# Splitting the value weighing into four VectorE operations and moving the index copy from GpSimd to ScalarE in a graph attention kernel

**Profile.** The page is one execution under the profiler, slowest core; times in us unless marked ns, Lnnn a source line. Parts: engine busy times, 40 slices in busy tenths (PEclk is TensorE's granted clock), DMA queues, the critical chain, the costliest instruction groups (busy, mean ns, idle before and its releaser), DMA issues.

```text
span 5732.0 us, 109329 instructions
## 1 busy us (share of the span) xinstructions
PE 4695.1 (82%) x21799; PEld 3488.3 (61%) x21800; DVE 4035.9 (70%) x7800; ACT 2555.1 (45%) x6983; POOL 3213.7 (56%) x3264
## 2 busy tenths in 40 slices
PE   5979999988879799988999788899899983229990
PEld 3467777777744677777777446777677762217660
DVE  4568888777878688788888787788787878800008
ACT  0155655555610565565555115555565653302210
POOL 2167777777711777777777117777777761140004
PEclk9999999999989899999999899999999995559995
DMA  5477777777733777777777338777777763321214
GB/s 156 146 227 231 231 230 228 230 227 229 227 115 133 233 229 229 229 232 231 230 228 218 116 131 244 229 228 232 229 229 229 231 201 110 113 92 60 90 50 132
DMA packets 555951, 1091.15 MB, mean 190 GB/s; under 512 B 92317, under 2 KB 353869, under 8 KB 555872
## 3 DMA queue, kind: packets, MB, share of 16 engines
q0 software_dynamic: 246976, 814.13, 47.3%
q1 hardware_dynamic: 301696, 269.65, 15.7%
q10 hardware_dynamic: 7200, 6.56, 0.3%
HBM read 969.02 MB, written 122.43 MB: 190 GB/s over the span
## 4 chain that ended last, share of the span: by engine, by line
POOL 39%; issue 26%; PE 16%; DVE 13%; DMA 3%; POOLq 1%; DVEq 1%; ACT 1%; SPq 0%; ACTq 0%
POOL s_ring L869 37%; PE psQ L1047 4%; PE psQ L608 4%; PE psT L622 2%; PE psA L622 2%; DMA s_ring<-kv_dram,s_idxb 2%; PE psA L1131 2%; PE psQ L1075 1%; DVE s_ring L1371 1%; DVE s_ring L1372 1%; DVE s_W L1334 1%; DVE s_zr L1335 1%; DVE s_W L1331 1%; DVE s_W L1330 1%; DVE s_W L1329 1%
## 5 line engine op out<-in xcount | busy, mean ns | idle before, releaser
L869 POOL DMA_INDIRECT s_ring<-kv_dram,s_idxb x2640 | 2872.6, 1088 | 902.4 <-issue 768.1
L1075 PE MATMUL psQ<-s_qring,s_OH 128*128 128x264 f32 x5280 | 1508.0, 412 | 163.0 <-DVE s_prod L1422 143.4
L1131 PE MATMUL psA<-s_W,s_G 128*128 128x272 f32 x5280 | 1509.7, 412 | 96.8 <-DVE psA L1506 92.2
L1416 DVE TENSOR_TENSOR s_prod<-psQ,s_ring 128x1024 f32<-128x1024 f32 x660 | 806.8, 1222 | 687.7 <-DMA s_ring<-kv_dram,s_idxb 490.0
L1075 PEld LDWEIGHTS psQ<-s_qring,s_OH 128*128 128x128 f32 x5280 | 963.2, 197 | 337.6 <-issue 189.7
L1131 PEld LDWEIGHTS psA<-s_W,s_G 128*128 128x128 f32 x5280 | 917.6, 194 | 243.8 <-issue 135.9
L916 ACT ACTIVATE s_G<-s_iota_r,s_ndl 128x128 f32<-128x128 f32 x2640 | 882.3, 392 | 12.9 <-PE psA L1055 10.7
L1431 DVE TENSOR_REDUCE s_alpha<-s_prod 128x32 f32<-128x1056 f32 x660 | 827.1, 1253 | 23.8 <-DVE s_prod L1422 0.3
L969 ACT ACTIVATE s_acc<-psA x1320 | 517.7, 392 | 726.2 <-PE psA L1118 703.6
L1495 DVE TENSOR_TENSOR s_W<-s_ring,s_PP 128x1024 f32<-128x1024 f32 x660 | 806.5, 1222 | 36.9 <-PE psA L1131 15.0
L931 ACT ACTIVATE s_OH<-psG 128x512 f32<-128x512 f32 x660 | 394.0, 597 | 611.1 <-PE psG L1064 609.5
(11 more groups left out here) (235 smaller groups left out, 4477.7 us busy)
## 6 DMA issues: line engine op xcount, KB each, us to landing
s_qring<-qx_dram SPq DMA_DIRECT2D x1320, 132.0 KB
s_ring<-kv_dram,s_idxb POOLq DMA_INDIRECT x2640
qx_dram<-s_ring POOLq DMA_DIRECT2D x75, 521.0 KB, 4.3
kv_dram<-s_ring POOLq DMA_DIRECT2D x75, 512.0 KB, 3.2
s_G<-qx_dram SPq DMA_DIRECT2D x75, 257.0 KB, 2.8
s_res<-res_dram SPq DMA_DIRECT2D x165, 64.5 KB
slots_dram<-s_prod POOLq DMA_DIRECT2D x16, 512.0 KB, 9.6
s_ring<-in_w SPq DMA_DIRECT2D x16, 512.0 KB, 4.6
```

Source lines behind the costliest of these rows:

```text
L869: pool.indirect_dma_start(kv[:, an.r, t, :], None, kv_dram, bass.IndirectOffsetOnAxis(ap=idxb[:, an.r, t:t + 1], axis=0)).then_inc(kv_in[a ...
L1075: last = pe.matmul(psQ[:, j, 0:QW], OH[:, j, :], qring[:, 2 * x.i + h, :], start=True, stop=True)
L1131: last = pe.matmul(here, G[:, q.r, q.i * J + j, :], W[:, q.half, j, :, :].rearrange("p h w -> p (h w)"), start=False, stop=True, skip_grou ...
L1416: dve.tensor_tensor(prod[:, :, :, 0:HD], split(psQ[:, :, 0:D]), split(kv[:, x.r, x.tiles, 0:D]), ALU.mult).then_inc(s["k_used"], 1)
```

**Old kernel.**

| | before |
|---|---|
| median of three runs | 5718.53 us |
| the profiled execution: its own time | 5733.96 us |
| its span | 5732.0 us |
| TensorE busy | 4695.1 us (82%) |
| VectorE busy | 4035.9 us (70%) |
| GpSimd busy | 3213.7 us (56%) |
| ScalarE busy | 2555.1 us (45%) |
| within 1000 to 1100 us (edge stage): TensorE, VectorE, GpSimd, ScalarE busy | 90.56, 81.49, 76.65, 61.00 us |
| DMA share and rate in those 100 us | 0.79, 232 GB/s |

**Reference program.**

```python
kj = k[src] + e                       # rows gathered by source node
vj = v[src] + e
alpha = jnp.einsum('ehd,ehd->eh', q[dst], kj) / jnp.sqrt(d)
ex = jnp.exp(alpha - m[dst])          # m: maximum over the edges of a destination
w = ex / (denom[dst] + EPS)
out = segment_sum(w[:, :, None] * vj, dst)   # 8 heads of 32 columns
```

**Patch.** VectorE's one operation of 1024 columns becomes a loop of four operations of 256 columns, one for each tile; the last of them signals that the quad's values have been used. The copy of the indices leaves GpSimd: ScalarE copies those of the next batch in its pass i = 2, behind the small copy of the weights into the columns of W (line 959) and ahead of moving sums out. GpSimd still waits for that copy's signal before the first gather of a batch.

```diff
                         pool.wait_ge(s["v_used"], x.n + 1)
                         if i == 0:
-                            held(pool)
-                            pool.tensor_copy(idxb[:, an.r, :], srcV[:, ds(x.t, T)]).then_inc(s["idx_done"], 1)
                             pool.wait_ge(s["idx_done"], an.g + 1)
                         held(pool)
...
+                def copy_indices(bn):
+                    if bn is None:
+                        return
+                    act.activation(idxb[:, bn.r, :], srcV[:, ds(bn.B * T, T)], ACT.Copy).then_inc(s["idx_done"], 1)
...
                         weight_columns(newer)
                         if i == 1:
                             copy_factors(batch(-1))
+                        if i == 2:
+                            copy_indices(batch(1))
                         retire(newer, 0, words[1])
...
-                    dve.tensor_tensor(W[:, x.half, :, :, 0:HD], split(kv[:, x.r, x.tiles, D:2 * D]),
-                                      PP[:, x.r, x.tiles, :, 0].unsqueeze(3).to_broadcast([P, J, HEADS, HD]), ALU.mult
-                                      ).then_inc(s["v_used"], 1)
+                    for j in range(J):
+                        last = dve.tensor_tensor(W[:, x.half, j, :, 0:HD],
+                                                 kv[:, x.r, x.i * J + j, D:2 * D].rearrange("p (h d) -> p h d", h=HEADS),
+                                                 PP[:, x.r, x.i * J + j, :, 0].unsqueeze(2).to_broadcast([P, HEADS, HD]),
+                                                 ALU.mult)
+                    last.then_inc(s["v_used"], 1)
```

**Outcome.** The edit cost 9.5% of the run time.

The changed kernel takes 6271.52 us (median of four runs, 6257.15 to 6281.82), the kernel before 5727.51 us in the same comparison: the ratio is 1.0951, 95% interval 1.0907 to 1.0996. It is slower by 544 us, and its time lies 32 us above the upper end of the stated range (6,240 us). The profiled execution has a span of 6255.2 us, 523 us more than before.

What follows compares the result with a forecast made beforehand. It took a loop through ScalarE's late index copy as the bound: 9.7 + 3.4 + 10.7 + 0.25 + 0.8, with additions 25.5 us against 23.0 us a batch; 410 us, less escaping batches about 380 us, giving 6,100 us (5,960 to 6,240).

Steps and rivals of the forecast that it cites:

- the loop: Edge stage, through four engines: eight gathers, landing, work to line 959, index copy, next gather; 25.5 us a batch, exceeding 23.0 us.
- 23.0 us a batch: GpSimd's gather stream before the change: 20.0 us of gathers, 2.3 us of holding, 0.7 us for index copy and wait.
- The fear on the other side: Edge stage: ScalarE runs ahead, indices ready in time; 1.8 us a batch saved, about 5,430 us; faster by over 0.5%: 0.06.
- the way from the score product (queries times keys) of pass i = 1 to the index copy: From VectorE's multiply after the eighth gather's landing to line 959's end: 10.7 us, plus 0.3 us for the longer weighing.
- The other terms: Eight gathers 9.7 us, landing until VectorE multiplies 3.4, remaining holding 0.4, copy about 0.25, copy to first gather 0.8.
- how the first part of the loop is made up: Batch start: eight gathers take 9.7 us, then 3.4 us until the last has landed and VectorE multiplies; 0.4 us holding.
- what escapes: First batches of each layer avoid the 2.5 us wait, leaving about 380 us of the 410 us loss over 165 batches.
- what the split saves: GpSimd's savings, some 1.1 us a batch from less holding, drop out because it waits for ScalarE in every batch.
- the holding of gathers: Gathers starting inside a weighing are held, 2.3 us a batch; four pieces remove about half, some 1.1 us.

**Why the direction was right and the size was not.**

**The main cause.** ScalarE copies the indices of the next batch late in its pass i = 2. GpSimd, which is free for that batch about when pass i = 1 ends, has to wait for it, and that closes a loop: gathers of a batch, their landing, two passes of scores and sums, the copy, the next gathers. The kernel waited in 161 of 165 batches for that copy, 999.8 us in all. With the copy two passes earlier and nothing else altered the kernel took 5431.2 us in place of 6271.5: the place of the copy costs 840 us. With the copy moved but the weighing left whole it took 6411.8 us, with the split alone 5450.6 us. So the split is a gain of 284 us against 5735.0 us for the kernel before (its median beside these runs), and the copy's place turns it into a loss of 544 us.

**Right: the loop outlasts a batch of the kernel before.** The prediction added the loop up from the old trace to 25.5 us and set it against 23.0 us a batch. Measured in the first layer, a batch went from 23.19 to 26.38 us on average; it was 27.03 us in the one that was followed on the timeline from its first gather to the next batch's first. The fear on the other side, that ScalarE is early enough, 1.8 us a batch are saved and the time is 5,430 us, describes the run with the copy two passes earlier: 5431.2 us. That the number fits so closely is partly luck: it counted 1.1 us a batch for gathers held less and 0.7 us for the index copy, while the split alone saved 1.71 us a batch and the early copy on top of it at most about 0.1 us. With the early copy GpSimd waits for buffers and TensorE is 95% busy, so GpSimd no longer sets the pace.

**Wrong, the step that failed: the way from the score product (queries times keys) of pass i = 1 to the index copy.** The prediction took 10.7 us for it from the old trace (to the end of the small copy of weights just ahead of the index copy), plus 0.3 us for the longer weighing: 11.0 us. In the changed kernel it measured 11.95 us, the mean of 138 batches (of each layer the first four and the last five left out). That is 0.95 us too little, 157 us over 165 batches. In the batch that was followed, one of the longest, it was 13.04 us (1115.10 to 1128.14). The other terms held: from the first gather to that product 13.60 us on average where 13.5 were added, and 0.80 us from the end of the index copy to the next gather, in the batch followed, where 0.8 were added.

The cause is TensorE's clock. The 10.7 us had been read where the granted clock was 1.00. In the changed kernel TensorE waits 3.1 us a batch on average, because the first product of the batch waits for late gathers, and behind most of these waits the granted clock falls: in 126 of the 138 batches it was below 0.97 from the first gather to the next batch's first. In the batch followed the wait was 2.97 us, and 1.45 us later the granted clock fell to 0.54 for 7.42 us, mostly the 1.2 GHz level; four matmuls that took 1.1 us take 2.0 us there, and the maxima, the factors and the copy queue up behind them. Where the changed kernel ran the way at a granted clock of 1.00 (42 of the 138 batches), it took 10.88 us, close to the 11.0 us of the prediction; where the clock was below 0.90 (59 batches), 12.92 us. With matmuls whose results are never read put into that wait, the granted clock of the stage went from 0.91 to 1.00, the way to 10.90 us on average, and the kernel to 6016.3 us. So about 255 us or more of the loss are clock, not work. A duration read at full clock isn't valid for a schedule that makes the engine wait longer.

The Trainium skill, on the page TensorE: Matmul & The Clock Gate, section "HAM oscillation — how this bites in real kernels", describes a loop whose wait for data lowers the clock anew in every round, and advises restructuring the loop so that the array stays at full clock. The trace agrees for most rounds and not for all: the granted clock fell behind the wait of 2.97 us, it stayed at 1.00 behind one of 3.04 us three batches later, and filling the wait kept it at 1.00 throughout the stage.

**Right, but partly by luck: how the first part of the loop is made up.** The prediction let the score product of pass i = 1 wait for eight gathers and their landing. In the batch followed TensorE released that product last (0.59 us): the product of pass i = 0 waited 3.70 us for the first four gathers, started 8.02 us after the first gather, and the next one followed 5.07 us later. TensorE came last in 121 of the 138 batches; in 16 it was the gathers, as predicted. The two ways are nearly equally long: the eighth gather, issued at 1110.92, landed by the median of 3.7 us about 0.5 us before the product started. That is why 13.5 us fit.

**Wrong, a smaller step: what escapes and what the split saves.** The prediction took 30 us off because the first batches of each layer would escape; all but four batches of the run waited. Against that, a batch of the kernel before took 23.19 us and not 23.0, which is 31 us the other way. It also let the split's saving drop out entirely, since GpSimd waits anyway. Inside the loop the split was still worth 140 us (6411.8 us with the weighing left whole, 6271.5 us with it split). Had the clock stayed up, the kernel would have come out near the 6016.3 us of the run with the filled wait, 84 us below the forecast of 6,100 us: the sum was a little large, and the clock, which it left out, took the time past the upper end of 6,240 us.

**Right: the holding of gathers.** A gather that meets a weighing is held until that ends, and four pieces let GpSimd in between: the mean gather fell from 1088 to 971 ns, the longest from 2028 to 1222 ns. With the split alone the mean was 979 ns, which at 2,640 gathers is 288 us less of GpSimd's time, and the kernel was 284 us faster. The prediction expected about half of the holding to go, 1.1 us a batch; the 109 ns a gather are 1.7 us a batch, three quarters of it. The Trainium skill, on the page SBUF — State Buffer, section "SBUF: two separate sides", says that VectorE and GpSimd share a port pair that one of them locks for a whole instruction, and that a VectorE operation with two SBUF inputs locks it against a GpSimd operation that reads SBUF. The trace agrees for the whole operation (a gather, which reads its indices from SBUF, took 1.91 us across a weighing of 1.22 us), and the runs add that GpSimd gets in between two VectorE instructions that follow at once (a gather that started inside the four pieces took 1.10 us).

**What to carry to other kernels.**

When a step moves to another engine, look up when that engine gets there, not how idle it is: a copy of 0.2 us on an engine at 45% cost 840 us because it stood two passes too late in a queue that is worked off in order. Draw the loop that the new wait closes, and add it up against the present period, with every term that depends on TensorE priced at the clock which the new waits will leave. Where a long two-input VectorE operation holds up GpSimd's gathers, cutting it into pieces is worth trying: here it cost 0.2 us a quad on VectorE and took 5% off the kernel.

**What the runs showed that I had not expected.**

- In the batch followed, a wait of 2.97 us of TensorE was followed by a granted clock of 0.54 for 7.42 us, although the engine was busy throughout those; it began 1.45 us after work had resumed. Three batches later a wait of 3.04 us was followed by a granted clock of 1.00.
- With matmuls put into that wait TensorE did 694 us more of them, and the kernel became 255 us shorter.
- Four independent VectorE operations of 256 columns, 419 ns each, end 1.42 us after the first begins, 0.20 us later than one of 1024; with the split alone the kernel was 284 us faster all the same.
